# Edge matrices by one-hot products: accumulators cleared one group behind the copy, and masks and products in two larger buffers

## The chip, the cores and the metric

The program runs on one core of one Trainium2 chip. The metric is the device time of one execution in microseconds. The kernel before took 1854.02 us in the median of three runs (1851.25 to 1856.01). The profile is of one execution of its own.

## The reference, cut to what matters

A graph of 3125 nodes with 256 features and 100000 edges goes through two graph stages and two feed-forward stages. What matters here is that every graph stage sums over edges, by the same edges each time:

```python
agg = segment_sum(w[:, None] * x[src], dst, num_segments=n)    # first graph stage, twice
deg = segment_sum(ones_like(dst), dst, num_segments=n)         # second one
norm = dinv[src] * dinv[dst]
out = segment_sum(h[src] * norm[:, None], dst, num_segments=n)
```

The edges are sorted by dst, and low nodes have many more edges than high ones (dst is the square of a uniform number).

## The kernel before

Since the edges stay the same, the kernel first builds two dense matrices from them (source node by destination node): the sum of edge weights and the count of edges. All later sums over edges are plain matrix products with these matrices, which are streamed from memory. The change lies in the stage that builds them.

**Pairs.** The 100000 edges are cut into 782 chunks of 128, one edge to a partition. The 3200 destination columns are cut into 400 windows of 8. A pair is a chunk and a window that it touches; in order of dst there are 1181 of them, padded to 1184 (`PPAD`). For each pair TensorE runs four matmuls (L2143 three times, L2144 once): the stationary operand is a mask of 128 edges by 128 lanes (the low seven bits of src), for the weights multiplied with one of three bf16 parts of the edge's weight; the moving operand is a mask of 128 edges by 200 columns (tile of src by place in the window), for the counts 208 columns. They accumulate in PSUM in one of eight accumulators, one per window (`ACCS`).

**VectorE** makes the operands (L1376 to L1385). For 16 pairs at once (`MASK_PAIRS`) it compares for the lane masks (L1376, 2048 columns), for the key masks (L1377, 3200) and for the degree columns (L1378, 128); then it multiplies the lane masks with the weights' parts, 8 pairs at a time (`BATCH`, L1385, 3072 columns, twice). Masks and products have three buffers each. Masks wait until the 16 pairs that last used the buffer are multiplied (`pair_done`), products likewise by eights. `pair_done` starts at `LEAD` = 48, so that all waits are for positive constants.

**TensorE's stream** (`lines`, L2123 to L2144) works by lines of 16 pairs: one load of 20 registers from a table in SBUF (L2126), 16 bank addresses and 4 numbers of windows' groups. Then come four quads of 4 pairs. Each quad waits until the accumulators of its last pair's group have been cleared (`acc_free`, L2136). The first quad of each batch also waits for the products (`batch_ready`). A turn of the loop has three lines, 48 pairs, and there are 24 turns and two lines more.

**ScalarE** (`take_group`, L870 to L887) takes windows by groups of two, 200 groups, ten to a unit. Two accumulators make a set, and there are four sets (`SETS`). For each group it waits for its last pair (`pair_done`), copies both accumulators to a stage buffer in SBUF (L878), waits for its own copy, and then clears the same set (L822 in `clear_to_loops`: a copy that also puts in the self-loops) for the group four later, which frees it (`acc_free`). The ends of ten groups are loaded into registers once per unit (L865). When a unit's ten groups are copied, SP writes the stage buffer to memory in eight pieces, one behind each copy of the next unit (L661).

Of the kernel before, what the change touches and what calls it, by code (L numbers as in the profile page):

```python
# [23 lines left out]
P = 128  # L24
# [43 lines left out]
BATCH = 8  # L68
# [4 lines left out]
MASK_SLOTS, PART_SLOTS = 3, 3  # L73
LEAD = MASK_SLOTS * MASK_PAIRS
UNROLL = MASK_SLOTS * MASK_BATCHES
BATCHES = -(-STEPS_P // MASK_PAIRS) * MASK_BATCHES
TURNS, TURNS_LEFT = divmod(BATCHES // MASK_BATCHES, MASK_SLOTS)
PPAD = BATCHES * BATCH
# [5 lines left out]
LINE = 16  # L84
# [70 lines left out]
def build_program(nc, a, out):  # L155
    with ExitStack() as ctx:
# [43 lines left out]
        pair_weight = pair_tab[:, 1:4, :].rearrange("p j n -> p (j n)").rearrange("p (g j n) -> p g j n", j=3, n=BATCH)  # L200
# [156 lines left out]
        hot_lane = [masks(act_c_flat, PART_SLOTS * part_cols, mask_cols), masks(act_a_late, 0, mask_cols), masks(act_a_late, mask_cols, mask_cols)]  # L357
        own_row = act_a_late[:, 2 * mask_cols + key_cols:2 * mask_cols + key_cols + PARTS]
# [23 lines left out]
        hot_key = [masks(early, hot_key_at, key_cols), masks(early, hot_key_at + key_cols, key_cols), masks(act_a_late, 2 * mask_cols, key_cols)]  # L382
# [390 lines left out]
        def _(act):  # L773
# [87 lines left out]
            with act.If(disordered < 1):  # L861
# [10 lines left out]
                def take_group(s, u4, k, end, again):  # L872
# [8 lines left out]
                    act.wait_ge(copies_done, s * (4 * UGROUPS) + group + 1)  # L881
                    if k == UGROUPS - 1:
                        act.sem_inc(unit_complete, 1)
                    if again:
                        clear_to_loops(first_bank, group + SETS, s).then_inc(acc_free, 1)

                def units_of(s, last):  # L887
                    for u4 in range(4):
                        final = last and u4 == 3
                        ends = ends_at(s * 4 + u4 + 1, HALF if final else UGROUPS)  # L890
                        for k in range(HALF, UGROUPS):
                            take_group(s, u4, k, ends[k - HALF], not final or k < UGROUPS - SETS)
                        degrees_of(u4, u4 % 2, s).then_inc(unit_summed, 1)
                        if not final:
                            following = (u4 + 1) % 4
                            s_of = s + 1 if u4 == 3 else s
                            stage_free(s_of * 2 + following // 2, following % 2)
                            for k in range(HALF):
                                take_group(s_of, following, k, ends[HALF + k], True)
# [3 lines left out]
                for k in range(HALF):  # L903
                    take_group(0, 0, k, ends[k], True)
# [369 lines left out]
        def _(dve):  # L1274
# [88 lines left out]
            with dve.If(disordered < 1):  # L1363
                def one_hots(step, turns):
                    for half in range(turns):
                        both_batches = step * MASK_SLOTS + half
                        first = ds(both_batches * MASK_PAIRS, MASK_PAIRS)

                        def of_pairs(column, rows_wide):
                            return column.rearrange("p (a k) -> p a k", k=2).unsqueeze(2).broadcast_to([P, MASK_TWOS, rows_wide, 2])  # L1370

                        def for_each(row, rows_wide):
                            return row.unsqueeze(1).broadcast_to([P, MASK_TWOS, rows_wide, 2])

                        dve.wait_ge(pair_done, both_batches * MASK_PAIRS + MASK_PAIRS)
                        dve.tensor_tensor(hot_lane[half], for_each(lane_wide, P), of_pairs(pair_lane[:, first], P), ALU.is_equal).then_inc(lane_made, 1)  # L1376
                        dve.tensor_tensor(hot_key[half][:, :, 0:WCOLS, :], for_each(key_wide, WCOLS), of_pairs(pair_key[:, first], WCOLS), ALU.is_equal)  # L1377
                        dve.tensor_tensor(hot_key[half][:, :, WCOLS:KCOLS, :], for_each(dst_wide, WIN), of_pairs(pair_dst[:, first], WIN), ALU.is_equal)  # L1378
                        dve.wait_ge(lane_made, both_batches + 1)
                        for b in range(MASK_BATCHES):  # L1380
                            slot = half * MASK_BATCHES + b
                            pair_weights = pair_weight[:, ds(step * UNROLL + slot, 1), :, :].rearrange("p g j (a k) -> p (g j) a k", k=2)
                            weighed = [P, 3, TWOS, P, 2]
                            dve.wait_ge(pair_done, (both_batches + 2) * MASK_PAIRS + b * BATCH)
                            dve.tensor_tensor(hot_parts[:, slot % PART_SLOTS], hot_lane[half][:, b * TWOS:(b + 1) * TWOS].unsqueeze(1).broadcast_to(weighed),  # L1385
                                              pair_weights.unsqueeze(3).broadcast_to(weighed), ALU.mult).then_inc(batch_ready, 1)

                with dve.Fori(0, TURNS) as step:
                    one_hots(step, MASK_SLOTS)
                one_hots(TURNS, TURNS_LEFT)  # L1390
# [624 lines left out]
        def _(pe):  # L2015
# [104 lines left out]
            with pe.If(disordered < 1):  # L2120
                freed = [pe.alloc_register(f"freed_{quad}") for quad in range(LINE_QUADS)]

                def lines(step, turns):  # L2123
                    for m in range(turns):
                        line = step * (UNROLL * BATCH // LINE) + m
# [5 lines left out]
                        for quad, free in enumerate(freed):  # L2131
                            batch, half = (m * LINE + quad * QUAD) // BATCH, quad % (BATCH // QUAD)
# [331 lines left out]
```

## Time and profile before

| | |
|---|---|
| median of three runs | 1854.02 us |
| the profiled execution | 1851.5 us |
| its span | 1849.7 us |
| TensorE busy with matmuls, whole span | 1703.9 us (92%) |
| VectorE / ScalarE busy, whole span | 947.2 / 568.7 us |
| building stage, first mask to last pair | 41.0 to about 550 us |
| granted clock of TensorE, mean | 0.979 of full speed |

Times in rows are microseconds from the start of the span. PE is TensorE, PEld its weight loads, DVE VectorE, ACT ScalarE, POOL GpSimd; a q behind an engine's name stands for its sequencer, which waits, loads registers and issues. "Idle before" tells how long the engine had nothing, and behind the arrow what ended that; "issue" there means that it waited for nothing that the profile shows.

### The profile page before, as it was taken

Reading aid. Unit: us, or ns where it says so; the run is one execution under the profiler, and the core shown is the slowest. Engines: PE = TensorE matmul, PEld = TensorE weight load, DVE = VectorE, ACT = ScalarE, POOL = GpSimd, SP = SyncE. Lnnn points to the kernel's source line nnn. Section 1 sums busy time; section 2 is a strip of 40 time slices with the busy share of each in tenths; the row PEclk is TensorE's granted clock in tenths of the full one; section 3 lists DMA queues with packets and bytes.
Section 4 is the critical chain, followed back from the end, with each engine's and each line's share of the span. In section 5 each row is a group of like instructions: output and inputs, shape, how many; then the busy total and the mean of one; then the engine's idle time right before and its main releaser. Section 6 shows DMA issues by size and latency. Waiting matters only on the chain.

```text
span 1849.7 us, 30944 instructions
## 1 busy us (share of the span) xinstructions
PE 1703.9 (92%) x10117; PEld 1362.5 (74%) x10118; DVE 947.2 (51%) x1613; ACT 568.7 (31%) x854; POOL 186.5 (10%) x263
## 2 busy tenths in 40 slices
PE   6999998888879999999999999999999999988795
PEld 4898888888776777777777777766677777766584
DVE  7999999998862310111143443644303324434236
ACT  2135677888880100000010111344200000014252
POOL 4000000000000100000000000000000000435553
PEclk9999999999999999999999999999999999989798
DMA  4103344454569445454443436700273343433365
GB/s 97 1 29 127 144 167 188 203 206 190 225 242 352 132 136 158 140 159 142 142 125 110 131 117 161 193 1 0 72 256 114 116 130 123 148 112 106 103 183 181
DMA packets 136920, 261.73 MB, mean 141 GB/s; under 512 B 22237, under 2 KB 74736, under 8 KB 136607
## 3 DMA queue, kind: packets, MB, share of 16 engines
q1 hardware_dynamic: 116824, 237.02, 39.8%
q0 software_dynamic: 5808, 14.70, 2.2%
q10 hardware_dynamic: 14230, 9.29, 1.7%
q8 instruction: 32, 0.52, 0.1%
q14 instruction: 26, 0.21, 0.0%
HBM read 161.13 MB, written 108.09 MB: 146 GB/s over the span
## 4 chain that ended last, share of the span: by engine, by line
issue 56%; PE 29%; ACT 6%; DVE 3%; another core or an unknown queue 2%; DMA 1%; ACTq 1%; POOL 1%; DVEq 1%; SPq 0%; POOLq 0%
PE ps L2143 12%; PE ps L2174 6%; PE ps L2144 4%; ACT wide L878 3%; ACT ps L822 2%; PE ps L2379 2%; PE ps L2395 2%; DVE act_c L1385 1%; PE ps L2387 1%; PE ps L2371 1%; PE ps L2191 0%; PE ps L2042 0%; DMA wide<-weight_matrix 0%; ACTq L865 0%
## 5 line engine op out<-in xcount | busy, mean ns | idle before, releaser
L2174 PE MATMUL ps<-wide 128*128 128x320 f32 (+1 forms) x2000 | 533.2, 427 | 0.0
L2174 PEld LDWEIGHTS ps<-wide 128*128 128x128 f32 x2000 | 378.3, 190 | 141.3 <-ACT act_c L1001 0.3
L2143 PE MATMUL ps<-early,act_c 128*128 128x200 bf16 x2400 | 298.5, 253 | 47.3 <-ACT ps L822 28.9
L2143 PEld LDWEIGHTS ps<-early,act_c 128*128 128x128 bf16 x2400 | 222.1, 98 | 62.5 <-issue 61.0
L2174 PE MATMUL ps<-wide,act_a 128*128 128x320 f32 (+1 forms) x1000 | 265.7, 428 | 2.4 <-DMA wide<-weight_matrix 2.4
L2174 PEld LDWEIGHTS ps<-wide,act_a 128*128 128x128 f32 x1000 | 190.8, 191 | 75.8 <-DMA wide<-weight_matrix 2.6
L878 ACT COPY wide<-ps 128x832 f32<-128x832 f32 x200 | 169.9, 850 | 130.5 <-PE ps L2144 128.6
L822 ACT ACTIVATE ps<-wide 128x832 f32 (+1 forms) x200 | 173.4, 868 | 41.7 <-ACT wide L878 33.3
L1385 DVE TENSOR_TENSOR act_c<-act_a,pair_tab 128x3072 bf16<-128x3072 bf16 x98 | 170.5, 1761 | 22.2 <-PE ps L2144 22.1
L1513 DVE TENSOR_TENSOR wide<-ps,rows 128x1280 f32<-128x1280 f32 x10 | 14.9, 1491 | 283.4 <-PE ps L2191 283.4
L2143 PE MATMUL ps<-act_a,act_c 128*128 128x200 bf16 x1152 | 140.4, 251 | 12.7 <-issue 7.1
L2191 PE MATMUL ps<-early,wide 128*128 128x256 f32 x500 | 115.4, 387 | 9.0 <-DVE wide L1804 7.1
L1174 POOL TENSOR_TENSOR small<-small 128x5 f32<-128x5 f32 x25 | 29.3, 1171 | 916.1 <-DVE small L1494 895.5
L2143 PEld LDWEIGHTS ps<-act_a,act_c 128*128 128x128 bf16 x1152 | 105.0, 97 | 19.0 <-issue 19.0
L2191 PEld LDWEIGHTS ps<-early,wide 128*128 128x128 f32 x500 | 96.8, 194 | 26.3 <-issue 10.0
L2144 PE MATMUL ps<-early,act_c 128*128 128x208 bf16 x400 | 102.8, 257 | 0.0
L2144 PE MATMUL ps<-early,act_a 128*128 128x208 bf16 x400 | 101.8, 255 | 0.0
L2144 PE MATMUL ps<-act_a 128*128 128x208 bf16 x384 | 97.2, 253 | 0.0
L937 ACT COPY wide<-ps 128x320 f32<-128x320 f32 x40 | 15.1, 429 | 250.0 <-PE ps L2174 199.6
L1377 DVE TENSOR_TENSOR early<-rows 128x3200 bf16<-128x3200 bf16 x50 | 91.3, 1826 | 0.0
L1385 DVE TENSOR_TENSOR act_c<-act_c,pair_tab 128x3072 bf16<-128x3072 bf16 x50 | 86.7, 1760 | 3.1 <-PE ps L2144 2.7
L1049 ACT COPY wide<-ps 128x1280 f32<-128x1280 f32 x5 | 6.1, 1226 | 253.6 <-PE ps L2197 253.6
(264 smaller groups left out, 1799.3 us busy)
## 6 DMA issues: line engine op xcount, KB each, us to landing
wide<-weight_matrix SPq DMA_DIRECT2D x90, 800.0 KB, 4.5
wide<-count_matrix SPq DMA_DIRECT2D x45, 800.0 KB, 4.6
weight_matrix<-wide SPq DMA_DIRECT2D x60, 480.0 KB, 2.5
count_matrix<-wide SPq DMA_DIRECT2D x60, 480.0 KB, 2.6
weight_matrix<-wide SPq DMA_DIRECT2D x20, 560.0 KB, 2.7
count_matrix<-wide SPq DMA_DIRECT2D x20, 560.0 KB, 2.7
wide<-weight_matrix SPq DMA_DIRECT2D x20, 400.0 KB, 3.7
routed_tokens<-in_x_dram SPq DMA_DIRECT2D x2, 3072.0 KB, 30.0
```

The lines of the kernel that those rows point to most:

```text
L822: return act.activation(ps[:, first_bank:first_bank + GROUP, 0:PCOLS].rearrange("p b (k c) -> p b k c", k=2), blocks.unsqueeze(2).broadcas ...
L878: act.copy(stage[half][:, :, k * GCOLS:(k + 1) * GCOLS].rearrange("p r (b j) -> p b r j", b=GROUP), group_ps.rearrange("p b (r j) -> p b r ...
L1174: pool.tensor_tensor(rstd[:, 0:SUPER], eps_var[:, 0:SUPER], neg_half[:, 0:SUPER], ALU.pow).then_inc(rstd_ready, 1)
L1377: dve.tensor_tensor(hot_key[half][:, :, 0:WCOLS, :], for_each(key_wide, WCOLS), of_pairs(pair_key[:, first], WCOLS), ALU.is_equal)
L1385: dve.tensor_tensor(hot_parts[:, slot % PART_SLOTS], hot_lane[half][:, b * TWOS:(b + 1) * TWOS].unsqueeze(1).broadcast_to(weighed), pair_w ...
L2143: nc.tensor.matmul(weights, hot_parts[:, slot % PART_SLOTS, part, two, :, k], hot_key[mask_slot][:, mask_two, 0:WCOLS, k], start=False, st ...
L2144: nc.tensor.matmul(counts, hot_lane[mask_slot][:, mask_two, :, k], hot_key[mask_slot][:, mask_two, :, k], start=False, stop=True, skip_gro ...
L2174: i = nc.tensor.matmul(ps[:, 2 * sub + h, 0:n], features[:, q * QUADS + t, h * P:(h + 1) * P], moving, start=q == 0 and t == 0, stop=q == ...
L2191: i = nc.tensor.matmul(tile_ps(bank, t), src_t[:, h, t * P:(t + 1) * P], w[:, h, :], start=h == 0, stop=h == KD - 1)
L2371: last = nc.tensor.transpose(ps[:, 0, k * P:(k + 1) * P], routed_here[n % XBUFS][:, k * P:(k + 1) * P], ident[:, :])
L2379: last = nc.tensor.matmul(ps[:, hidden_bank(n), 0:D], routed_t[n % 2][:, k * P:(k + 1) * P], moe_w1[:, k, ds(expert, D)], start=k == 0, st ...
L2395: last = nc.tensor.matmul(ps[:, reply_bank(n), 0:D], hidden_t[n % 2][:, k * P:(k + 1) * P], moe_w2[:, k, ds(expert, D)], start=k == 0, sto ...
```

## The change

Three things are changed, all in the stage that builds the matrices.

- **Clearing.** After the copy of a group, ScalarE clears the set of the group before, not its own; the copy that it waits for is then the one before. Only behind the tenth group of a unit it clears both. So a set is cleared one group later in ScalarE's order, and by a ScalarE that does not wait for the copy that it has just issued.
- **VectorE's sizes.** Masks are made for 24 pairs at once, products for 12, with two buffers of each instead of three. `LEAD` stays 48. Masks of a unit of 24 wait until the unit but one before is multiplied, products of a batch of 12 for the batch but one before. The last unit has 8 pairs.
- **TensorE's waits.** A line is still 16 pairs. The wait for products stands at each third quad (pairs 0, 12, 24, 36 of a turn) instead of each second one.

Beside it, the copies of the edge weights' parts into their table, ahead of the stage (L797), are split in two, since 1184 is not a multiple of 12.

```diff
-BATCH = 8
+BATCH = 12
...
-MASK_SLOTS, PART_SLOTS = 3, 3
+MASK_SLOTS, PART_SLOTS = 2, 2
...
             def keep_weights(n, f):
                 act.wait_ge(gathered, f + 1)
-                act.copy(pair_weight[:, :, n, :], over_banks(4 * (f % 2)).rearrange("p (g n) -> p g n", n=BATCH)).then_inc(fields_kept, 1)
+                act.copy(pair_weight[:, :, n, :], over_banks(4 * (f % 2))[:, 0:FULL_BATCHES * BATCH].rearrange("p (g n) -> p g n", n=BATCH))
+                act.copy(last_weight[:, n, :], over_banks(4 * (f % 2))[:, FULL_BATCHES * BATCH:PPAD]).then_inc(fields_kept, 1)
...
-                    act.wait_ge(copies_done, s * (4 * UGROUPS) + group + 1)
+                    if k > 0 and again(k - 1):
+                        act.wait_ge(copies_done, s * (4 * UGROUPS) + group)
+                        clear_to_loops((group - 1) % SETS * GROUP, group - 1 + SETS, s).then_inc(acc_free, 1)
                     if k == UGROUPS - 1:
+                        act.wait_ge(copies_done, s * (4 * UGROUPS) + group + 1)
                         act.sem_inc(unit_complete, 1)
-                    if again:
-                        clear_to_loops(first_bank, group + SETS, s).then_inc(acc_free, 1)
+                        if again(k):
+                            clear_to_loops(first_bank, group + SETS, s).then_inc(acc_free, 1)
...
-                        dve.wait_ge(pair_done, both_batches * MASK_PAIRS + MASK_PAIRS)
...
-                            dve.wait_ge(pair_done, (both_batches + 2) * MASK_PAIRS + b * BATCH)
...
+                    dve.wait_ge(pair_done, unit * MASK_PAIRS + LEAD - (MASK_SLOTS - 1) * MASK_PAIRS)
...
+                    dve.wait_ge(pair_done, unit * MASK_PAIRS + b * BATCH + LEAD - (PART_SLOTS - 1) * BATCH)
...
-                            batch, half = (m * LINE + quad * QUAD) // BATCH, quad % (BATCH // QUAD)
+                            batch, at = divmod(m * LINE + quad * QUAD, BATCH)

                             pe.wait_ge(acc_free, free)
-                            if half == 0:
+                            if at == 0:
                                 pe.wait_ge(batch_ready, step * UNROLL + batch + 1)
```

## Rows read from the trace of the kernel before

**Rows 1.** Busy time by stretch: us, then busy time and instructions of each engine, clock, DMA.

```profile
100.00:150.00 50.00, 46.97 (x509) 45.32 (x510) 50.00 (x40) 19.19 (x23) 0.00 (x0) 1.00 0.15 61
300.00:350.00 50.00, 43.21 (x467) 41.55 (x468) 46.86 (x38) 38.88 (x48) 0.00 (x0) 1.00 0.48 197
350.00:400.00 50.00, 43.70 (x475) 42.04 (x473) 46.63 (x37) 41.79 (x52) 0.00 (x0) 1.00 0.46 187
400.00:450.00 50.00, 42.63 (x444) 40.31 (x442) 44.34 (x35) 42.12 (x54) 0.00 (x0) 0.97 0.53 216
```

**Rows 2.** Who waited for whom, 60 to 300 us: total, times, longest.

```profile
PE ps L2143 <- DVE act_c L1385: 2.7, 4, 1.0
```

**Rows 3.** Timeline of TensorE: start, duration, engine, line, operation, tiles, count, [idle before].

```profile
112.58 0.21 PEld L2143 LDWEIGHTS ps<-early,act_c 128*128 128x128 bf16 x3 [0.36 <-issue]
112.86 0.25 PE L2144 MATMUL ps<-early,act_a 128*128 128x208 bf16 x1
...
113.58 0.25 PE L2144 MATMUL ps<-early,act_a 128*128 128x208 bf16 x1
```

**Rows 4.** L2126 in four stretches: min, median, max ns, first and last start us.

```profile
L2126 PEldq TENSOR_LOAD <-early x11: 1357/1362/1369, 61.2 to 123.4; - x11
L2126 PEldq FUSED_REGOPS  x7: 60/60/65, 61.1 to 116.8; - x7
L2126 PEldq TENSOR_LOAD <-early x28: 1357/1504/2199, 123.4 to 297.7; - x28
L2126 PEldq TENSOR_LOAD <-early x17: 1611/2083/2479, 304.3 to 414.4; - x17
L2126 PEldq TENSOR_LOAD <-early x17: 1359/1917/2185, 422.1 to 539.4; - x17
```

**Rows 5.** Timeline of VectorE; first, of the whole run, the first and last L1376 on act_c.

```profile
L1376 DVE TENSOR_TENSOR act_c<-rows,pair_tab x25: 1217/1220/1260, 41.0 to 526.4; 128x2048 bf16<-128x2048 bf16 x25
...
99.74 1.23 DVE L1376 TENSOR_TENSOR act_c<-rows,pair_tab 128x2048 bf16<-128x2048 bf16 x1
100.88 1.83 DVE L1377 TENSOR_TENSOR early<-rows 128x3200 bf16<-128x3200 bf16 x1
102.61 0.23 DVE L1378 TENSOR_TENSOR early<-rows 128x128 bf16<-128x128 bf16 x1
102.74 3.44 DVE L1385 TENSOR_TENSOR act_c<-act_c,pair_tab 128x3072 bf16<-128x3072 bf16 x2
106.08 1.24 DVE L1376 TENSOR_TENSOR act_a<-rows,pair_tab 128x2048 bf16<-128x2048 bf16 x1
```

**Rows 6.** Timeline of ScalarE.

```profile
113.87 0.85 ACT L878 COPY wide<-ps 128x832 f32<-128x832 f32 x1 [3.02 <-PE ps L2144]
...
402.26 0.85 ACT L878 COPY wide<-ps 128x832 f32<-128x832 f32 x1
403.30 0.87 ACT L822 ACTIVATE ps<-wide 128x832 f32 x1 [0.20 <-ACT wide L878]
404.11 0.85 ACT L878 COPY wide<-ps 128x832 f32<-128x832 f32 x1
```

**Rows 7.** Lines of TensorE's sequencer around 110 to 116 us, and L2143's first matmul.

```profile
L2126 PEldq TENSOR_LOAD <-early x1: 1357/1357/1357, 110.9 to 110.9; - x1
L2136 PEldq ALU_OP  x1: 32/32/32, 114.5 to 114.5; - x1
L2143 PEldq FUSED_REGOPS  x1: 42/42/42, 114.6 to 114.6; - x1
L2143 PEldq FUSED_REGOPS  x1: 42/42/42, 115.6 to 115.6; - x1
...
L2143 PE MATMUL ps<-early,act_c x2400: 248/250/368, 47.0 to 549.7; 128*128 128x200 bf16 x185
```

**Rows 8.** Timeline of TensorE and VectorE where VectorE waited for a pair.

```profile
428.59 0.38 PE L2144 MATMUL ps<-early,act_c 128*128 128x208 bf16 x1
...
429.14 1.76 DVE L1385 TENSOR_TENSOR act_c<-act_a,pair_tab 128x3072 bf16<-128x3072 bf16 x1 [2.77 <-PE ps L2144]
```

More of the change, by code:

```diff
@@ L83 @@
 QUAD = 4
-LINE = 16
 LINE_QUADS = LINE // QUAD
@@ L1388, in _, with masks_of, of_pairs, for_each @@
-                with dve.Fori(0, TURNS) as step:
-                    one_hots(step, MASK_SLOTS)
-                one_hots(TURNS, TURNS_LEFT)
+                def masks_of(unit, half, pairs):
+                    first, twos = ds(unit * MASK_PAIRS, pairs), pairs // 2
+                    def of_pairs(column, rows_wide):
+                        return column[:, first].rearrange("p (a k) -> p a k", k=2).unsqueeze(2).broadcast_to([P, twos, rows_wide, 2])
+                    def for_each(row, rows_wide):
+                        return row.unsqueeze(1).broadcast_to([P, twos, rows_wide, 2])
+                    dve.wait_ge(pair_done, unit * MASK_PAIRS + LEAD - (MASK_SLOTS - 1) * MASK_PAIRS)
+                    dve.tensor_tensor(hot_lane[half][:, 0:twos], for_each(lane_wide, P), of_pairs(pair_lane, P), ALU.is_equal).then_inc(lane_made, 1)
+                    dve.tensor_tensor(hot_key[half][:, 0:twos, 0:WCOLS, :], for_each(key_wide, WCOLS), of_pairs(pair_key, WCOLS), ALU.is_equal)
+                    dve.tensor_tensor(hot_key[half][:, 0:twos, WCOLS:KCOLS, :], for_each(dst_wide, WIN), of_pairs(pair_dst, WIN), ALU.is_equal)
+                    dve.wait_ge(lane_made, unit + 1)
@@ new lines, in products_of @@
+                def products_of(unit, half, b, weights, pairs):
+                    twos = pairs // 2
+                    weighed = [P, 3, twos, P, 2]
+                    dve.wait_ge(pair_done, unit * MASK_PAIRS + b * BATCH + LEAD - (PART_SLOTS - 1) * BATCH)
+                    dve.tensor_tensor(hot_parts[:, b % PART_SLOTS, :, 0:twos], hot_lane[half][:, b * TWOS:b * TWOS + twos].unsqueeze(1).broadcast_to(weighed),
+                                      weights.unsqueeze(3).broadcast_to(weighed), ALU.mult).then_inc(batch_ready, 1)
@@ new lines, in whole_unit @@
+                def whole_unit(unit, half):
+                    masks_of(unit, half, MASK_PAIRS)
+                    for b in range(MASK_BATCHES):
+                        weights = pair_weight[:, ds(unit * MASK_BATCHES + b, 1), :, :].rearrange("p g j (a k) -> p (g j) a k", k=2)
+                        products_of(unit, half, b, weights, BATCH)
+                with dve.Fori(0, TURNS) as step:
+                    for half in range(MASK_SLOTS):
+                        whole_unit(step * MASK_SLOTS + half, half)
@@ L2121, in _, with lines @@
                 freed = [pe.alloc_register(f"freed_{quad}") for quad in range(LINE_QUADS)]
-                def lines(step, turns):
-                    for m in range(turns):
-                        line = step * (UNROLL * BATCH // LINE) + m
+                def lines(step, pairs):
+                    for m in range(pairs // LINE):
+                        line = step * (LEAD // LINE) + m
                         _, (*banks, f0, f1, f2, f3) = nc.values_load_multi_w_load_instructions(
@@ L2142, in lines @@
                                 for part in range(3):
-                                    nc.tensor.matmul(weights, hot_parts[:, slot % PART_SLOTS, part, two, :, k], hot_key[mask_slot][:, mask_two, 0:WCOLS, k], start=False, stop=True, skip_group_check=True)
+                                    nc.tensor.matmul(weights, hot_parts[:, batch % PART_SLOTS, part, two, :, k], hot_key[mask_slot][:, mask_two, 0:WCOLS, k], start=False, stop=True, skip_group_check=True)
                                 nc.tensor.matmul(counts, hot_lane[mask_slot][:, mask_two, :, k], hot_key[mask_slot][:, mask_two, :, k], start=False, stop=True, skip_group_check=True).then_inc(pair_done, 1)
                 with pe.Fori(0, TURNS) as step:
-                    lines(step, MASK_SLOTS)
-                lines(TURNS, TURNS_LEFT)
+                    lines(step, LEAD)
+                lines(TURNS, PAIRS_LEFT)
             compute_end(pe, 1)
```

51 lines of the change are left out of this document (21 added, 30 removed).

## The prediction

> **What bounds the kernel now.** I read the views in this order: busy time by stretch, who waited for whom, the loads of TensorE's sequencer, one line of pairs on TensorE, then VectorE and ScalarE at the same place.
>
> The change touches only the stage that builds the edge matrices, from 41.0 to about 550 us. Busy time by stretch seems to name a bound per part: VectorE is busy 50.00 of 50 us in 100:150, ScalarE 42.12 of 50 in 400:450 [rows 1]. The waits contradict this for VectorE. In all of 60:300 TensorE waited 2.7 us for its products [rows 2]; the gap ahead of a line is put down to "issue" [rows 3].
>
> The loads of the sequencer show what issue means. Before each line of 16 pairs it loads 20 registers (L2126). From 61.2 to 123.4 us lie ten lines, 6.22 us each, and a load takes 1.36 us: 4.86 us remain. From 304.3 to 414.4 lie sixteen lines, 6.88 us each, with loads of 2.08 (median): 4.80 remain [rows 4]. So a line is **4.85 us of issuing plus the load**, over a wide range of loads; the loads are longer where DMA runs (share 0.15 in 100:150, 0.48 in 300:350 [rows 1]). The matmuls of a pair follow those of the pair before by 0.36 us, 5.76 us for 16, and the weight loads stand idle 0.36 us ahead of the next line, while the sequencer loads registers [rows 3]. TensorE's sequencer is the bound; VectorE, with 6.34 us for 16 pairs [rows 5], only keeps up with it.
>
> From 422.1 to 539.4 lie sixteen lines of 7.33 us with loads of 1.92 (median): 5.4 remain, 0.6 above 4.85, some 11 us in the 17 lines [rows 4]. These are waits for cleared accumulators. Here ScalarE is behind: copy to clear 1.04 us, clear to the next copy 0.81, so 1.85 us per group of two windows [rows 6], 7.4 us for 16 pairs in groups of four.
>
> **The change part by part.**
>
> *VectorE's work.* Starts follow each other by 1.14 us (2048 columns), 1.73 (3200), 0.13 (128) and twice 1.67 (3072) [rows 5]. Between 128 and 3200 columns that is 0.521 ns per column plus 0.063 us per instruction. For 24 pairs: masks 1.67 + 2.57 + 0.16 = 4.40 us, products 2.47 each, 9.34 in all, against 1.5 x 6.34 = 9.51. The 0.17 us per 24 pairs are worth nothing while the sequencer is the bound. The Trainium skill (Perfetto Trace Analysis, Optimizing Scalar/DVE Operations) says that larger operations help where the engine is saturated, and that smaller ones let work finish sooner where it is not saturated but makes others wait. By its first half this part gains 0.17 us for each of 27 units up to 300 us, 4.6 us in all; the rows put VectorE in the second half.
>
> *Start.* The first product must now wait for masks of 24 pairs: 41.0 + 4.40 + 2.47 + 0.09 (an instruction ends that much after the next one starts) = 48.0 [rows 5], and the first matmul 0.1 later, where it now starts at 47.0 [rows 7]. **+1.1 us.**
>
> *Two buffers.* Products of batch j wait for batch j-2, masks of a unit for the unit but one before. The second product of a unit can therefore start only when the whole unit before is multiplied, and the masks and first product of the next unit queue behind it: 2.47 + 4.40 + 2.47 + 0.09 = 9.43 us from the end of one unit to the readiness of the next but one. Take a turn of three lines (48 pairs, two units) whose first load ends at 0, with loads a before its first and b before its second line. A line's first matmul comes 0.37 us behind the end of its load (110.9 + 1.36 = 112.2 [rows 7]; weights 112.58 [rows 3]), and a pair ends 0.52 after it began. So the last pair of the turn before ends 0.37 + 15 x 0.36 + 0.52 = 6.29 us behind its third line's load. That load ended 4.98 + a before 0 (a turn's last line issues for 5.1 now, from 116.9 + 1.36 to 123.4 [rows 4], and loses a wait). VectorE takes 0.17 to wake (428.97 to 429.14 [rows 8]). The products for pairs 24 to 35 are then ready at 1.48 - a + 9.43 = 10.9 - a. The sequencer asks for them at the third quad of the second line: 4.75 + b + 2.3 = 7.05 + b (third quad 2.4, fourth 3.4 us behind a load's end now [rows 7]; 0.1 less in a line with one wait fewer). It stands still for **3.87 - a - b**. With 1.36 twice that is 1.15 us, three times up to 124 us: 3.4. From 124.5 to 300 (28 loads, median 1.50, up to 2.20 [rows 4]) I read the loads of each of nine turns; their sums run from 2.72 to 4.06 and the stalls add up to 5.4. From 300 to 420 no load is under 1.61 and nearly all sums exceed 3.87: 0. Later some 1.2, mostly under waits for ScalarE: 0.7. **+9.5 us**; 7.5 if VectorE woke in 0.04 like ScalarE (113.83 [rows 3] to 113.87 [rows 6]), 12 if in 0.3 (which stands for any step here that I read 0.13 short).
>
> *Fewer waits in TensorE's stream.* At a quad with both waits the one for the accumulator is an instruction of its own (114.5), and the one for the batch follows 0.1 us later [rows 7]. A turn has six such quads now and four then: 49 fewer in 74 lines. **-4.9 us**; between 0 (if the queue of matmuls hides it) and -6.
>
> *Clearing behind the next copy.* ScalarE no longer waits for its own copy: copy and clear follow in 0.81 each, 1.62 instead of 1.85 per group. Its load of group ends, too, falls under a copy and a clear. But a group's accumulators now come back only after the **next** group is multiplied and copied. For a quad whose last pair lies in group g, TensorE needs the clear of g-4; it now follows the copy of g-3. If that group's last pair is number i of the line, the clear ends at 0.37 + 0.36i + 0.52 + 0.04 + 0.80 + 0.87 + 0.03 = 2.63 + 0.36i us behind the load's end [rows 3, 6], and the fourth quad asks at 3.3. In groups of five i is 0 to 4: stalls 0, 0, 0.05, 0.41, 0.77, mean 0.25 per line. In groups of four i is 3 to 6: 0.41 to 1.49, mean 0.95. In groups of six i is at most 2: none. Today the clear follows g-4's own copy: i is -1 or less for fives (no stall) and -1 to 2 for fours.
>
> Pairs (a quarter of the matmuls) per copy (half of ScalarE's instructions) tell the groups' size: 4.9 in 300:350, 4.6 in 350:400, 4.1 in 400:450 [rows 1]; before 300 they are larger. With 7.3 lines in each 50 us: 300:350 2.2 us, 350:400 3.5, 400:422 2.2, where there is none now; behind 422 17 lines at 0.9, 15.3, in place of 11. Sum +12.2; I take **+11**, as ScalarE's shorter cycle also ends its lag there. Bounds: +4 (only the 5-pair lines lose) and +14 (ScalarE's queue adds 0.2 per line).
>
> ScalarE's split copies of the weights (three more, 8 columns each) lie ahead of the stage, where VectorE ends last; nothing. SP's writes hang on the copies, whose order stays; `unit_complete`, now behind a clear, is waited for only at the last unit, whose ninth group clears nothing.
>
> Sum: 1.1 + 9.5 - 4.9 + 11 = **+16.7 us**. All that follows shifts with the stage's end, since the next stage reads the matrices that the last copies complete. The profiled execution took 1851.5 us (1849.7 of span, 1.8 around), the median of the runs is 1854.0: 1868.2 on the one, **1870.7** on the other.
>
> **Rivals.** (a) *The engines' own times decide*: VectorE bounds to 300 us, ScalarE after it. For it: their busy shares. Then the stage gives back the 11 us of waits for clearing, 4.6 of VectorE and 4.9 of waits, less 1.1: 1834.6 if all of it came, some 1843 with half. It decides from the point where a clear arrives before the fourth quad asks, so if i stays at 1 or less. Against it: TensorE waited 2.7 us for VectorE in 240 us [rows 2]. What the Trainium skill says of saturated engines (Perfetto Trace Analysis, Optimizing Scalar/DVE Operations) is on its side. (b) *VectorE's buffers suffice* (the sequencer runs less far ahead than I think): 1.1 - 4.9 + 11 = +7.2, 1861.2. (c) *The clear comes in time*, only the buffers cost: 1.1 + 9.5 - 4.9 = +5.7, 1859.7. (d) *Both are hidden*: -3.8, 1850.2, as if little had been done.
>
> **How the numbers follow.** Forecast 0.66 (its own range 1861 to 1878: from 1.1 + 7.5 - 6 + 4 = +6.6 to 1.1 + 12 - 3 + 14 = +24), (a) 0.07, (b) 0.11, (c) 0.10, (d) 0.06. The range has to hold 0.8: 1857 to 1878 takes in the forecast, (b) and (c). 0.3% is 5.6 us, about what a measurement of this kernel can tell from no change. Slower by more: the forecast, (b) and half of (c), 0.82. Within: half of (c) and (d), 0.11. Faster: (a), 0.07.
>
> **What would show it.** The stage's last copy near 567 us instead of 550. The first loads of L2126 three lines apart by 19.5 us instead of 18.6, with TensorE waiting for VectorE's products at about pair 24 of every turn before 300 us. TensorE's waits for ScalarE's clearing appearing from 300 us on, where there are next to none. ScalarE: copy to clear 0.8, and idle time before copies from 400 us. Issue per line shorter by 0.07 on average where nothing stalls. I am wrong if TensorE's waits for VectorE stay under 4 us in 60:300, or if those for ScalarE fall.

## The result, and the profile after

The changed kernel took **1866.45 us** in the median of ten runs (1862.57 to 1872.05), against 1852.63 (1846.06 to 1856.01) of the kernel before beside it: a ratio of **1.0084**, 95% interval 1.0066 to 1.0103. The profiled execution took 1866.42 us, its span 1864.7, 15.0 more than before.

The lines have moved: the load of registers is now L2143, the matmuls are L2160 and L2161, the copy of a group is L882, the clear L826, VectorE's masks L1384 to L1386 and its product L1393.

The page, busy times of the engines and two groups of ScalarE (busy and mean, then idle before and its releaser):

```profile
PE 1706.8 (92%) x10117; PEld 1364.3 (73%) x10118; DVE 939.5 (50%) x1492; ACT 553.4 (30%) x857; POOL 187.0 (10%) x263
...
L882 ACT COPY wide<-ps 128x832 f32<-128x832 f32 x200 | 170.2, 854 | 198.7 <-PE ps L2161 196.8
...
L826 ACT ACTIVATE ps<-wide 128x832 f32 (+1 forms) x200 | 173.3, 875 | 6.4 <-issue 6.4
```

VectorE and ScalarE are both busy for less time than before (939.5 for 947.2 us, 553.4 for 568.7). ScalarE has no less to do: its copies and clears take as long as before (170.2 and 173.3 us for 169.9 and 173.4), but overlap more. TensorE does not profit: ScalarE waits 198.7 us ahead of its copies, where it waited 130.5 before. Busy time by stretch tells the same; compare the last two rows with [rows 1]:

```profile
100.00:150.00 50.00, 45.72 (x494) 43.62 (x492) 48.26 (x26) 17.56 (x23) 0.00 (x0) 1.00 0.13 52
...
350.00:400.00 50.00, 41.39 (x449) 39.70 (x447) 43.01 (x24) 38.22 (x51) 0.00 (x0) 1.00 0.49 199
400.00:450.00 50.00, 42.01 (x437) 39.63 (x435) 42.18 (x23) 39.63 (x54) 0.00 (x0) 0.97 0.47 191
```

**The loads of registers** show where the time went. Nine lines from the fourth to the thirteenth load, first of the kernel before, then of the one after, and behind that the other stretches after, which answer to [rows 4]:

```profile
L2126 PEldq TENSOR_LOAD <-early x10: 1357/1360/1367, 67.6 to 123.4; - x10
```

```profile
L2143 PEldq TENSOR_LOAD <-early x10: 1357/1360/1364, 66.4 to 124.8; - x10
L2143 PEldq TENSOR_LOAD <-early x27: 1357/1566/2292, 124.8 to 296.3; - x27
L2143 PEldq TENSOR_LOAD <-early x17: 1359/2109/2562, 302.7 to 415.5; - x17
L2143 PEldq TENSOR_LOAD <-early x18: 1361/2036/3280, 422.8 to 554.2; - x18
```

With the same loads, nine lines take 58.4 us instead of 55.8: 19.5 a turn instead of 18.6. From the start and end of each single load I added up two things per stretch, the loads themselves and what lies between the end of one and the start of the next ("issue", stalls included). Lines are counted from 1; the last column is the start of the 74th line's load, from which stretches and start add up.

| us: loads / issue | fourth load at | lines 4 to 39 (to about 300) | lines 40 to 57 (to about 425) | lines 58 to 73 | 74th load at |
|---|---|---|---|---|---|
| before | 67.6 | 56.0 / 174.0 | 36.7 / 87.7 | 27.9 / 89.3 | 539.4 |
| after | 66.4 | 56.0 / 180.2 | 35.9 / 90.6 | 33.3 / 91.7 | 554.2 |
| clearing alone | 66.3 | 56.7 / 174.0 | 36.0 / 93.1 | 32.8 / 92.5 | 551.3 |
| sizes alone | 66.3 | 55.2 / 180.8 | 36.6 / 87.6 | 28.4 / 89.0 | 543.9 |
| sizes, half the key masks | 68.3 | 56.0 / 172.0 | 36.7 / 87.5 | 28.7 / 88.4 | 537.6 |
| the same, waits put back | 68.1 | 56.0 / 174.3 | 36.8 / 87.8 | 29.0 / 88.9 | 541.0 |
| ScalarE's loop written out | 67.3 | 56.8 / 174.0 | 39.6 / 87.0 | 28.8 / 82.4 | 535.7 |

The lower rows are the experiments below. Before 300 us the loss is issue (+6.2). Behind that it is issue again (+2.9 and +2.4), and at the end longer loads (+5.4).

**VectorE**, two products and the masks between them (answers to [rows 5]), and **TensorE** at the same place (to [rows 3]):

```profile
87.58 2.56 DVE L1393 TENSOR_TENSOR act_c<-act_c,pair_tab 128x4608 bf16<-128x4608 bf16 x1 [0.47 <-PE ps L2161]
90.05 1.75 DVE L1384 TENSOR_TENSOR act_a<-rows,pair_tab 128x3072 bf16<-128x3072 bf16 x1
91.72 2.65 DVE L1385 TENSOR_TENSOR act_a<-rows 128x4800 bf16<-128x4800 bf16 x1
94.29 0.25 DVE L1386 TENSOR_TENSOR act_a<-rows 128x192 bf16<-128x192 bf16 x1
94.45 5.24 DVE L1393 TENSOR_TENSOR act_c<-act_a,pair_tab 128x4608 bf16<-128x4608 bf16 x2
```

```profile
96.71 0.25 PE L2161 MATMUL ps<-early,act_c 128*128 128x208 bf16 x1
97.15 0.44 PE L2160 MATMUL ps<-act_a,act_c 128*128 128x200 bf16 x3 [0.18 <-DVE act_c L1393]
```

The product at 87.58 was blocked until a pair was multiplied (0.47 us idle). From its start to TensorE's restart at pair 24 of the turn (97.15) pass 9.57 us. In the waits this looks small, 60 to 300 us (answers to [rows 2]):

```profile
PE ps L2160 <- DVE act_c L1393: 4.5, 9, 0.9
```

The kernel with the clearing alone, whose VectorE is as before, has 4.5 us in this row too, so the row does not tell the two apart. Only part of each standstill is put down to VectorE. In the first turns the second line issues in 5.54 to 5.66 us, where the third experiment has 4.60 without a standstill, so the sequencer stands still for about 1 us. TensorE was idle for 0.18 us here and its weight loads for 0.42, since matmuls were still queued. The sequencer records an instruction of its own for every pair's addresses, and their times show the standstills whole. In lines 4 to 39 after, it pauses twelve times for more than 0.3 us between two of them within a line, where 0.08 us is usual. Beyond that usual time the pauses add up to 9.7 us. Each ends 0.04 us behind the end of a product of VectorE, and ten of them stand at the third quad of a turn's second line. In the kernel before, and with the clearing alone, there is no such pause in these lines.

**ScalarE** (answers to [rows 6]): copy to clear 0.74 to 0.75 us instead of 1.04, with a wait for a pair where work now runs out.

```profile
401.66 0.85 ACT L882 COPY wide<-ps 128x832 f32<-128x832 f32 x1
402.41 0.87 ACT L826 ACTIVATE ps<-wide 128x832 f32 x1
403.21 0.86 ACT L882 COPY wide<-ps 128x832 f32<-128x832 f32 x1
403.95 0.88 ACT L826 ACTIVATE ps<-wide 128x832 f32 x1
405.79 0.85 ACT L882 COPY wide<-ps 128x832 f32<-128x832 f32 x1 [0.95 <-PE ps L2161]
```

Groups of ScalarE from 300 to 560 us, of the kernel before and the one after (busy, mean ns, idle before and releasers):

```profile
L878 ACT COPY wide<-ps 128x832 f32<-128x832 f32 x128 | 108.5, 848 | 19.0 <-PE ps L2144 17.5 <-issue 1.1
L822 ACT ACTIVATE ps<-wide 128x832 f32 (+1 forms) x124 | 107.7, 868 | 20.3 <-ACT wide L878 19.1
```

```profile
L826 ACT ACTIVATE ps<-wide 128x832 f32 (+1 forms) x126 | 109.3, 876 | 0.0
L882 ACT COPY wide<-ps 128x832 f32<-128x832 f32 x126 | 107.1, 855 | 57.7 <-PE ps L2161 55.7 <-issue 1.4
```

The 20.3 us of idle time ahead of the clears (19.1 of them put down to its own copy) are gone, and 38.7 us more ahead of the copies have come, nearly all put down to waiting for pairs: ScalarE is faster and starved.

### The profile page after: what moved, and what is told of

Same layout as the page of the kernel before. It is cut to its first block, busy times and chain, and to the rows that moved or that the text cites. A ratio compares the mean times of both kernels' runs of the same rounds, so it can differ in the third digit from the quotient of the medians.

```text
span 1864.7 us, 30606 instructions
## 1 busy us (share of the span) xinstructions
PE 1706.8 (92%) x10117; PEld 1364.3 (73%) x10118; DVE 939.5 (50%) x1492; ACT 553.4 (30%) x857; POOL 187.0 (10%) x263
## 4 chain that ended last, share of the span: by engine, by line
issue 57%; PE 31%; DVE 4%; ACT 3%; another core or an unknown queue 1%; DMA 1%; ACTq 1%; POOL 1%; DVEq 1%; SPq 0%; POOLq 0%
PE ps L2160 14%; PE ps L2191 5%; PE ps L2161 4%; PE ps L2412 2%; PE ps L2396 2%; ACT ps L826 2%; DVE act_c L1393 2%; ACT wide L882 1%; PE ps L2404 1%; PE ps L2059 1%; PE ps L2388 0%; PE ps L2208 0%; ACTq L869 0%; PE ps L2245 0%
## 5 line engine op out<-in xcount | busy, mean ns | idle before, releaser
L2160 PE MATMUL ps<-early,act_c 128*128 128x200 bf16 x1800 | 226.8, 255 | 52.7 <-issue 27.9
L2160 PE MATMUL ps<-act_a,act_c 128*128 128x200 bf16 x1752 | 217.1, 253 | 21.3 <-ACT ps L826 13.1
L882 ACT COPY wide<-ps 128x832 f32<-128x832 f32 x200 | 170.2, 854 | 198.7 <-PE ps L2161 196.8
L2160 PEld LDWEIGHTS ps<-early,act_c 128*128 128x128 bf16 x1800 | 166.8, 98 | 67.4 <-issue 65.7
L2160 PEld LDWEIGHTS ps<-act_a,act_c 128*128 128x128 bf16 x1752 | 161.7, 98 | 29.7 <-issue 28.7
L826 ACT ACTIVATE ps<-wide 128x832 f32 (+1 forms) x200 | 173.3, 875 | 6.4 <-issue 6.4
L1530 DVE TENSOR_TENSOR wide<-ps,rows 128x1280 f32<-128x1280 f32 x10 | 14.9, 1492 | 285.1 <-PE ps L2208 285.1
L2161 PE MATMUL ps<-early,act_c 128*128 128x208 bf16 x600 | 154.2, 257 | 0.0
L2161 PE MATMUL ps<-act_a 128*128 128x208 bf16 x584 | 149.1, 255 | 0.0
L1393 DVE TENSOR_TENSOR act_c<-act_a,pair_tab 128x4608 bf16<-128x4608 bf16 (+1 forms) x49 | 124.5, 2540 | 39.4 <-PE ps L2161 39.0
L1393 DVE TENSOR_TENSOR act_c<-act_c,pair_tab 128x4608 bf16<-128x4608 bf16 x50 | 127.1, 2555 | 9.8 <-PE ps L2161 9.3
L2396 PE MATMUL ps<-act_a,wide 128*128 x252 | 69.3, 400 | 4.4 <-DVE wide L1910 3.4
L1232 POOL DMA_INDIRECT expert_replies<-wide,small x63 | 62.1, 986 | 62.0 <-DVE wide L1916 56.0
```

The costliest lines, as they stand in the source:

```text
L826: return act.activation(ps[:, first_bank:first_bank + GROUP, 0:PCOLS].rearrange("p b (k c) -> p b k c", k=2), blocks.unsqueeze(2).broadcas ...
L882: act.copy(stage[half][:, :, k * GCOLS:(k + 1) * GCOLS].rearrange("p r (b j) -> p b r j", b=GROUP), group_ps.rearrange("p b (r j) -> p b r ...
L1232: pool.indirect_dma_start(out=replies[:, :], out_offset=bass.IndirectOffsetOnAxis(ap=row_at[:, i:i + 1].bitcast(U32), axis=0), in_=reply[i ...
L1393: dve.tensor_tensor(hot_parts[:, b % PART_SLOTS, :, 0:twos], hot_lane[half][:, b * TWOS:b * TWOS + twos].unsqueeze(1).broadcast_to(weighed ...
L2160: nc.tensor.matmul(weights, hot_parts[:, batch % PART_SLOTS, part, two, :, k], hot_key[mask_slot][:, mask_two, 0:WCOLS, k], start=False, s ...
L2161: nc.tensor.matmul(counts, hot_lane[mask_slot][:, mask_two, :, k], hot_key[mask_slot][:, mask_two, :, k], start=False, stop=True, skip_gro ...
```

## The experiments

**Clearing alone.** The kernel before with the change in `take_group` only.

```diff
-                    act.wait_ge(copies_done, s * (4 * UGROUPS) + group + 1)
+                    if k > 0 and again(k - 1):
+                        act.wait_ge(copies_done, s * (4 * UGROUPS) + group)
+                        clear_to_loops((group - 1) % SETS * GROUP, group - 1 + SETS, s).then_inc(acc_free, 1)
...
```

> Only the clearing is moved behind the next group's copy; VectorE's sizes and buffers are those of the kernel before. Theory (the clear comes back one group later, TensorE's sequencer asks for it at a line's fourth quad): no change up to 300 us, then waits of TensorE for the clear where there were none; 9 to 12 us slower than the kernel before, ratio 1.005 to 1.0065. Rival (ScalarE's own cycle decides, 1.62 instead of 1.85 us per group): 8 to 11 us faster, ratio 0.994 to 0.996.

Measured: 1.0073 (1.0048 to 1.0099). Nearly all of it lies behind line 39: issue +5.4 and +3.2 us, loads +4.9 in the last stretch. No gain from ScalarE's shorter cycle is seen. The sequencer's own instructions show what it waits for. In lines 40 to 57 it pauses thirteen times (6.1 us in all, counted as above) until 0.04 us behind the end of a clear, where the kernel before has one such pause (0.8 us); in lines 58 to 73 it does so 21 times (15.3 us) for 15 (10.7). All of them with the clearing alone stand at the third or fourth quad of a line.

**Sizes alone.** The kernel before with 24 and 12 pairs and two buffers, clearing as before.

```diff
-BATCH = 8
+BATCH = 12
...
-MASK_SLOTS, PART_SLOTS = 3, 3
+MASK_SLOTS, PART_SLOTS = 2, 2
...
```

> Only VectorE's sizes and buffers are changed (masks for 24 pairs, products for 12, two buffers each); a set is cleared right behind its own copy, as before. Theory (two buffers make TensorE wait 3.87 - a - b per turn, less 0.2 us per turn for two waits fewer): between 3 and 6 us slower, the whole of it between 60 and 300 us, with turns of 19.3 instead of 18.6 us up to 125 us. Rival (VectorE is the bound up to 300 us and larger operations help): 4 to 9 us faster.

Measured: 1.0028 (1.0015 to 1.0042). Issue is 6.8 us longer in lines 4 to 39 and within 0.3 behind them. The two losses add up to about what was measured together, within the intervals: 0.73% and 0.28% against 0.84%.

**Sizes alone, VectorE made faster.** The kernel of the experiment before, with half of the key masks' columns set once, ahead of the loop. It leaves out half of the edges' sums.

```diff
-dve.tensor_tensor(hot_key[half][:, 0:twos, 0:WCOLS, :], for_each(key_wide, WCOLS), of_pairs(pair_key, WCOLS), ALU.is_equal)
+dve.tensor_tensor(hot_key[half][:, 0:twos, 0:WCOLS // 2, :], for_each(key_wide[:, 0:WCOLS // 2, :], WCOLS // 2), of_pairs(pair_key, WCOLS // 2), ALU.is_equal)
...
+                for half in range(MASK_SLOTS):
+                    dve.memset(hot_key[half][:, :, WCOLS // 2:WCOLS, :], 0.0)
```

> As the run with VectorE's sizes alone, but only half of the columns of the key masks are compared in each unit; the other half is cleared once before the loop, so that half of the edges' sums are left out. This takes 1.25 us out of VectorE's 9.43 us between the end of one unit and the readiness of the next but one, and nothing out of TensorE's work. Theory: TensorE's wait, 2.6 - a - b, is gone everywhere; turns of 18.4 us up to 125 us and 8 to 10 us less than the run with the sizes alone between 60 and 300 us, against up to 3 us more at the start for the clearing. So 2 to 5 us faster than the kernel before. Rival (TensorE's wait is due to where the waits stand in its stream, not to VectorE's chain): as the run with the sizes alone, turns of 19.3 us.

Measured: nine lines from the fourth load take 55.1 us, against 58.4 with the masks in full:

```profile
L2139 PEldq TENSOR_LOAD <-early x10: 1357/1359/1364, 68.3 to 123.4; - x10
```

Issue falls to 172.0 in lines 4 to 39, 8.8 under the sizes alone and 2.0 under the kernel before. So the loss is the chain of VectorE's work through the two buffers, and what is left is a small gain in these lines. The total was 1.0017 (1.0004 to 1.0030), slower where I had expected 2 to 5 us less. In the profiled run the 74th load came 1.8 us earlier than before (537.6), but the stage's last copy began only 0.2 us earlier (549.95 for 550.13); why the last line took longer was not tried.

**Old sizes, two buffers.** 16 and 8 pairs as before, with the third buffer taken away and a turn of two lines.

```diff
-MASK_SLOTS, PART_SLOTS = 3, 3
+MASK_SLOTS, PART_SLOTS = 2, 2
...
```

> The kernel before, with its sizes (masks for 16 pairs, products for 8) and clearing, but two buffers of each instead of three; a turn has two lines instead of three, so that the loop's jump of 0.38 us comes 37 times instead of 24. Theory (the second product waits for the whole unit before, and the next masks and first product queue behind it: 0.17 + 1.67 + 3.00 + 1.67 + 0.09 us = 6.6 us; TensorE then waits 3.2 us less two loads in a line, a little less behind a jump): turns of two lines of about 13.0 us instead of 12.4 up to 125 us, TensorE waits for VectorE there; 5 us for the jumps and 5 to 9 for the waits, 10 to 14 us slower than before, ratio 1.005 to 1.0075. Rival (the larger sizes, not the number of buffers, made TensorE wait): 5 us slower, for the jumps alone, and no more waits for VectorE than before.

Measured: 1.0024 (1.0008 to 1.0041). Waits, 60 to 300 us:

```profile
PE ps L2142 <- DVE act_c L1385: 15.0, 26, 1.2
```

Against [rows 2] that is 12.3 us more, with VectorE's instructions unchanged. Not all of it is lost: 16 of the 26 waits, 11.4 of the 15.0 us, end where a line's first matmul starts anyway, 0.37 us behind the end of the load. Turns of two lines took 12.7 us at first, where the second line issues in 5.29 to 5.33 us; where nothing stalls it takes 5.12 to 5.13. So two buffers of the old sizes make the sequencer stand still for some 0.2 us in a turn, where the larger sizes cost about 1 us. The total, 4.4 us slower, is no more than the 5 us that the rival had for the jumps alone; 10 to 14 us were expected. Fewer buffers do make TensorE wait, but the standstill of 1 us takes fewer buffers and larger sizes together. Three buffers of the larger sizes were not tried.

**More waits in TensorE's stream.** The kernel before, with the wait for products at all four quads of a line instead of two.

```diff
-                            if half == 0:
-                                pe.wait_ge(batch_ready, step * UNROLL + batch + 1)
+                            pe.wait_ge(batch_ready, step * UNROLL + batch + 1)
```

> The kernel before with the wait for VectorE's products at every quad instead of every second one: six more waits per turn of 48 pairs, 148 in all, each long fulfilled. Theory (TensorE's sequencer bounds the stage and such a wait costs it 0.1 us): 12 to 15 us slower, ratio 1.0065 to 1.008, spread evenly over the stage, issue per line 0.2 us longer. Rival (the queue of matmuls hides the sequencer): no change.

Measured: 0.9998 (0.9981 to 1.0015). Nine lines from the fourth load took 56.0 us for 55.8. The 148 added waits (two in each of 74 lines) cost next to nothing, as the rival had it, in which the queue of matmuls hides the sequencer; the price of 0.1 us per wait was wrong for these places.

**The first quad's wait ahead of the load.** The kernel before.

```diff
+                        pe.wait_ge(batch_ready, step * UNROLL + m * LINE // BATCH + 1)
                         _, (*banks, f0, f1, f2, f3) = nc.values_load_multi_w_load_instructions(
...
-                            if half == 0:
+                            if half == 0 and quad > 0:
```

> The kernel before with the wait for the products of a line's first quad put ahead of the load of registers; the wait of the third quad stays. The run with a wait at every quad showed that waits in the middle of a line cost nothing. Theory (only a wait between the end of the load and a line's first matmul costs, 0.1 us, since TensorE is then idle): issue per line 0.1 us shorter, 7 us less in 74 lines, and some 1 us back since VectorE must be ready 2 us earlier; 4 to 7 us faster, ratio 0.996 to 0.998. Rival (no fulfilled wait costs anything): no change, and then the saving of the shorter issue in the changed kernel is of another origin.

Measured: 1.0005 (0.9985 to 1.0024). Issue between two loads was unchanged where nothing stalls (4.69, 4.72 to 4.76 and 5.06 us in a turn). Moving the wait over the load brings nothing, and does not yet tell what the wait costs: it lies between two loads either way.

**The waits put back where VectorE is fast.** The third experiment's kernel, with a wait (for a product that is there) at the first quad of every line again.

```diff
-                            if at == 0:
+                            if at == 0 or quad == 0:
```

> The larger sizes with half of the key masks' comparison left out (that half is set once ahead of the loop, so half of the edges' sums are missing), as in e3_sizes_half_keys, and in addition TensorE waits for its products at the first quad of every line, which are there already (the batch that the line starts in). Question: a turn of three lines issues in 4.70, 4.60 and 5.00 us there, in the kernel before in 4.70, 4.72 and 5.08. Theory (a wait at the first quad costs about 0.1 us, since nothing is queued behind a load of registers that could hide it; one within a line costs next to nothing): the second and third line issue in 4.70 and 5.08 again, 0.2 us per turn more than in e3, some 4 us of stage. Rival (the difference comes from something else in the loop's body, such as the distances of the waits or the addresses): 4.60 and 5.00 as in e3.

Measured in one run, nine lines again:

```profile
L2139 PEldq TENSOR_LOAD <-early x10: 1357/1360/1367, 68.1 to 123.9; - x10
```

55.8 us for 55.1, and 174.3 us of issue for 172.0 in lines 4 to 39, of which 24 have the added wait: (174.3 - 172.0) / 24 = **0.10 us each**. So a wait at a line's first quad costs 0.1 us, even if what it waits for is long there, and by the run with a wait at every quad one further on in the line costs nothing that can be seen.

**The wait one quad early.** The kernel before with its waits at the second and fourth quad, so at no line's first.

```diff
+                pe.wait_ge(batch_ready, 1)
...
-                            if half == 0:
-                                pe.wait_ge(batch_ready, step * UNROLL + batch + 1)
+                            if half == 1 and not (turns < MASK_SLOTS and m == turns - 1 and quad == LINE_QUADS - 1):
+                                pe.wait_ge(batch_ready, step * UNROLL + batch + 2)
```

> The kernel before, where TensorE waits for its products one quad earlier than it needs them: at the second and fourth quad of a line instead of the first and third, so at no line's first quad (the very first batch is waited for ahead of the loop). The number of waits stays. Theory (only a wait at the first quad costs, 0.1 us): lines issue in 4.60, 4.62 and 4.98 us instead of 4.70, 4.72 and 5.08 where nothing stalls, so 0.3 us less per turn, 5 to 7 us less stage; VectorE must have its products 4 pairs (1.4 us) earlier, which it has after the first lines, so at most 2 us of waits come back: total 3 to 7 us shorter. Rival (the place of a wait is free): issue unchanged, total within 2 us.

Measured: 1.0013 (0.9995 to 1.0031). Where nothing stalls, lines do issue in 4.64, 4.59 and 5.00 us as expected. But VectorE is not 4 pairs ahead, and nine lines take longer than before:

```profile
L2126 PEldq TENSOR_LOAD <-early x10: 1359/1361/1362, 67.0 to 124.4; - x10
```

My bound of 2 us for the waits that come back was wrong: 57.4 us instead of 55.8 here alone. VectorE keeps up with TensorE, and has next to nothing to spare.

**ScalarE's loop written out.** The kernel before, whose loop over the first four blocks is unrolled.

```diff
-                with act.Fori(0, SUPERS - 1) as s:
+                for s in range(SUPERS - 1):
```

> The kernel before with ScalarE's loop over the first four of five blocks written out, so that its addresses are constants: copy to clear 0.88 instead of 1.04 us, 1.69 instead of 1.85 us per group, and the clear stays behind its own copy. Theory (up to the last block ScalarE's cycle bounds the lines of groups of four, and the clear of the group's own set comes in time otherwise): TensorE's waits for clears between 400 and 500 us fall; 2 to 5 us faster, ratio 0.997 to 0.999. Rival (TensorE's waits there come from the distance between the copy and the fourth quad, not from ScalarE's cycle): no change.

Measured: **0.9984** (0.9967 to 1.0000), so at the edge of what can be told from no change. From 300 to 560 us (columns as above), and three operations of the timeline:

```profile
L878 ACT COPY wide<-ps 128x832 f32<-128x832 f32 x128 | 108.7, 849 | 28.7 <-PE ps L2144 27.5
L822 ACT ACTIVATE ps<-wide 128x832 f32<-128x832 bf16 x124 | 107.7, 868 | 5.0
```

```profile
403.12 0.84 ACT L878 COPY wide<-ps 128x832 f32<-128x832 f32 x1
403.99 0.87 ACT L822 ACTIVATE ps<-wide 128x832 f32<-128x832 bf16 x1
404.79 0.85 ACT L878 COPY wide<-ps 128x832 f32<-128x832 f32 x1
```

Copy to clear is 0.87 us here instead of 1.04, with the clear still behind its own copy. Issue in lines 58 to 73 falls by 6.9 us, while the loads of lines 40 to 57 took 2.9 us longer. So ScalarE's lag did cost about 6.9 us there, and a shorter cycle is worth something where a set is not given back later for it.

**Two combinations**: ScalarE's loop written out with the wait ahead of the load, and with the wait one quad early.

> The last two edits together. Theory: their sum, 6 to 12 us faster than the kernel before, ratio 0.9935 to 0.997. Rival (both only shift the waiting): within 3 us of the kernel before.

> e10_wait_one_quad_early with ScalarE's loop over the first four blocks of the stage written out (as in e6_scalar_unrolled, which was 0.16% shorter than the kernel before). If both cure waits of different places, the gains add up: 6 to 10 us less than the kernel before. If the stage's shorter issue only meets ScalarE's pace behind 400 us, the gain is that of the written-out loop alone, 3 to 5 us.

Measured: 0.9996 (0.9981 to 1.0011) and 0.9985 (0.9970 to 0.9999). Neither placing of the wait adds anything that can be seen to the written-out loop. That loop alone has the lowest ratio found, 0.16% under the kernel before, and (1.0084 / 0.9984, from two comparisons) 1.0% under the changed one.

## Why the prediction was right, and where it was not

**The bound.** That the busiest engines do not set the time is shown. Both that the change relieves were busy for less time, and the kernel lost. With a faster VectorE and the old waits at the lines' first quads, lines 4 to 39 issued for 174.3 us, where the kernel before has 174.0. That TensorE's sequencer is the bound is shown for the load and what stands right behind it, and not for the whole line: 148 waits added between queued matmuls cost nothing, and the matmuls alone take 5.76 of a line's 6.2 us. Rival (a) is refuted by the clearing alone and the sizes alone, (b) and (d) by the sizes alone, (c) by the clearing alone, each of which is slower. The Trainium skill (Perfetto Trace Analysis, Optimizing Scalar/DVE Operations) says that larger operations can raise throughput where the engine is saturated. That gain did not come: VectorE's busy time fell by 7.7 us, and the sizes alone made the kernel 0.28% slower. Smaller operations were not tried.

**Start.** The first matmul did start 1.0 us later, as forecast (48.05 for 47.02), but the step failed behind it: the fourth load began at 66.4 instead of 67.6. TensorE ran at half clock until about 54 us before, and until about 51.3 after. Busy time by stretch, first of the kernel before, then of the one after (behind the engines the granted clock):

```profile
50.00:52.00 2.00, 2.00 (x14) 1.71 (x13) 2.00 (x3) 0.00 (x0) 0.00 (x0) 0.50 0.24 9
52.00:54.00 2.00, 2.00 (x15) 1.74 (x14) 0.51 (x2) 0.00 (x0) 0.00 (x0) 0.55 0.00 0
```

```profile
50.00:52.00 2.00, 2.00 (x17) 1.81 (x16) 2.00 (x3) 0.00 (x0) 0.00 (x0) 0.67 0.57 9
52.00:54.00 2.00, 2.00 (x25) 2.00 (x24) 2.00 (x2) 0.00 (x0) 0.00 (x0) 1.00 0.00 0
```

The fourth load came as early, at 66.3, with the clearing alone, where nothing ahead of it is changed. So the place of the clock's rise moves this by over 1 us from one run to another, as much as the whole term.

**Two buffers.** Right for the changed kernel. Up to 300 us I had 3.4 + 5.4 = 8.8 us of standstill; the sizes alone issue for 8.8 us more there than the same with a faster VectorE (180.8 - 172.0), and the pauses of the sequencer that end with a product add up to 9.7 us in the changed kernel. In the first turns it was 5.54 - 4.60 = 0.94 to 1.06 us where 1.15 was worked out. The same kind of sum for two buffers of the old sizes came out too high (0.2 us in a turn, where turns of 13.0 for 12.4 us were expected). The mark of 4 us in the waits was met with 4.5, but says nothing, as the clearing alone has the same.

**Fewer waits.** The sum was right and its reason was not. I priced any wait at 0.1 us; the 148 added ones were free. What costs 0.1 us is a wait at a line's first quad. By chance the change takes away 49 of just these: the second and third line of a turn no longer have one. Measured for 24 of them: 2.0 us less issue than before (third experiment), for 2.4.

**Clearing.** Right in its mechanism, and near in its sum by chance. The sequencer does stand still until a clear that comes later, at the third quads as well as at the fourth that I had alone. Between 300 and 425 us I had 7.9 us, and the clearing alone lost 5.4 in issue. Behind that I had 3.1 and measured 3.2 in issue, and 4.9 us of longer loads that I had not foreseen. Also wrong was the mark that I had set, that TensorE's waits for ScalarE would appear where there were next to none, and that I would be wrong if they fell. In these rows they were there before, and fell in total; 300 to 570 us, before and after:

```profile
PE ps L2143 <- ACT ps L822: 25.9, 22, 2.2
```

```profile
PE ps L2160 <- ACT ps L826: 21.5, 16, 2.3
```

The waits name the last releaser alone. A standstill of the sequencer at the fourth quad, with matmuls still queued and a long load right behind, is put down to "issue". The time between loads shows it, and so do the sequencer's pauses that end with a clear: in lines 40 to 57 one before (0.8 us) and twelve after (6.1), in lines 58 to 73 15 (10.7) and 22 (14.6).

**The sum.** In its stretches: start -1.2 for +1.1, lines 4 to 39 +6.2 for +6.4 (8.8 - 2.4), lines 40 to 57 +2.1 for +6.7, lines 58 to 73 +7.8 for +2.7. That gives +14.9 for +16.9 at the 74th load (the 74th line's wait is not in it). The stage's last copy began at 567.7 for 550.1, where I had 567 for 550. Not all that follows shifted with it, as I had it: the span is 15.0 us longer and not 17.6. From that copy to the end of the span it took 1299.6 us before and 1297.0 after, and 1291.9 with two buffers of the old sizes, where nothing behind the stage was changed either; what makes this part differ between runs was not tried. The forecast of 1870.7 is 4.2 us above the median of 1866.45; 1.4 of these are the kernel before, whose median of ten runs is 1852.6 and not 1854.0. Two errors, one each way, lie behind 300 us, and the part behind the stage varies by more than the forecast missed, so that the sum is better than its parts, by luck.

## What to carry to other kernels

Ask which wait ends last in a stage before making its busiest engine faster: here two engines got through their work in less busy time, and the kernel lost 0.84%, since TensorE got its accumulators back later and VectorE got its buffers later. When buffers are made larger and fewer, work out the chain from "buffer free" to "next but one ready" against the consumer's period; 9.4 us of work in a chain of two larger buffers did not fit where three smaller ones had hidden theirs. Price a wait by its place: behind a load of registers it cost 0.1 us, between queued matmuls nothing.

## What was not expected of the hardware

**Long loads and the clock.** A load of 20 registers takes 1.36 us when little moves by DMA. The longest after took 3.28 us, from 429.2 on. Stretches of 2 us around it, after:

```profile
429.00:431.00 2.00, 1.39 (x16) 1.14 (x13) 2.00 (x2) 2.00 (x4) 0.00 (x0) 1.00 0.82 334
431.00:433.00 2.00, 0.16 (x2) 0.17 (x3) 2.00 (x2) 0.49 (x1) 0.00 (x0) 1.00 0.99 403
433.00:435.00 2.00, 2.00 (x17) 1.80 (x16) 2.00 (x2) 1.21 (x2) 0.00 (x0) 0.65 0.00 0
435.00:437.00 2.00, 2.00 (x14) 1.72 (x13) 2.00 (x2) 0.41 (x1) 0.00 (x0) 0.50 0.70 287
437.00:439.00 2.00, 1.93 (x21) 1.69 (x19) 0.88 (x2) 1.84 (x3) 0.00 (x0) 1.00 0.07 29
```

The DMA engines were busy at 0.82 and 0.99 (334 and 403 GB/s) while the load was under way. TensorE was idle for 2.45 us ahead of the matmuls that followed, and ran at half clock, 1.2 GHz, from about 433.6 to about 437:

```profile
432.84 0.44 PE L2160 MATMUL ps<-early,act_c 128*128 128x200 bf16 x3 [2.45 <-issue]
```

The clock fell four times after between 420 and 540 us, each time behind an idle gap of TensorE of 2.05 to 2.65 us, and twice before, behind gaps of 1.88 and 1.98. The Trainium skill (TensorE: Matmul & The Clock Gate, HAM oscillation — how this bites in real kernels) tells of the clock falling in idle gaps between bursts of matmuls; the rows here agree. By stretches of 20 us from 420 to 540, 3.6 us of full clock were lost before (0.91 in two of them) and 6.8 after (0.91, 0.94, 0.98, 0.88, 0.95, 1.00), so up to some 3 us of the loss in lines 58 to 73 are the clock's. The loads are longer there with the clearing alone too (32.8 us), and not with the sizes alone (28.4). Why the loads are longer when the clearing is moved was not tried.

**A wait that is already fulfilled** can cost 0.1 us or nothing, by its place alone, as the two experiments with added waits show.
